# Normalising the residual on GpSimd instead of VectorE, and a later place for two loads, in a fused attention and feed-forward layer

## What was changed

Subtracting the mean and multiplying by the reciprocal deviation, in `ln2`, moves from VectorE to GpSimd (`ln2_subtract`) in slices 1 to 3, two operations for each of the 8 chunks through the two halves of `ta`; VectorE keeps the four operations of the rounding. `ln2_rstd` moves from key tile 26 to 22 and `ln2` from phase 13 to 11. The loads of the next pair's keys and values, so far issued at the head of a pair, ahead of everything else there, are issued from the loop over phases, at phases 1 and 12, in slices 1 to 3.

```diff
--- before.py
+++ after.py
@@ -152,7 +152,7 @@
     def store_v(p):
         sp.dma_start(out=t["Vd"][p], in_=t["vres"][p]).then_inc(S[f"s_v{p % 2}"], 16)
 
-    def load_kv(n):
+    def load_k(n):
 
         if n == NP:
             for par in range(2):
@@ -161,6 +161,8 @@
             sp.wait_ge(S["s_v1"], 16 * 3)
         sp.wait_ge(S["qk"], (n - 1) * NKT)
         sp.dma_start(out=t["kb"][n % 2], in_=t["Kd"][n % NP]).then_inc(S[f"l_k{n % 2}"], 16)
+
+    def load_v(n):
         sp.wait_ge(S["av"], (n - 1) * NPH)
         sp.dma_start(out=t["vb"][(n + 1) % 2], in_=t["Vd"][n % NP]).then_inc(S[f"l_v{(n + 1) % 2}"], 16)
 
@@ -203,8 +205,9 @@
                     sp.wait_ge(S["s_v0"], 16)
                     sp.wait_ge(S["av"], NPH)
                     sp.dma_start(out=t["vb"][0], in_=t["Vd"][7]).then_inc(S["l_v0"], 16)
-            if NP <= n + 1 < NPAIR:
-                load_kv(n + 1)
+            if n + 1 == NP:
+                load_k(NP)
+                load_v(NP)
             if n >= 2:
                 sp.wait_ge(S["resid"], n - 1)
             sp.dma_start(out=t["xo"][n % 2], in_=t["x_own"][p * 128:(p + 1) * 128, s * SW:(s + 1) * SW]
@@ -223,6 +226,10 @@
                     load_w2(s - 1, u)
                     load_mask(s - 1, u)
             for i in range(NPH):
+                if n + 1 < NPAIR and i == 1:
+                    load_k(n + 1)
+                if n + 1 < NPAIR and i == 12:
+                    load_v(n + 1)
                 for fs, u in units_ending(n * NPH + i):
                     if u + W1R < NU1:
                         load_w1(fs, u + W1R)
@@ -275,6 +282,18 @@
             g.wait_ge(S["psq"], n - s)
             g.tensor_tensor(t["accq"], t["accq"], t["psq"], ALU.add).then_inc(S["acc"], 1)
 
+    def ln2_subtract(s):
+
+        g.wait_ge(S["rstd2"], s + 1)
+        for ch in range(NP):
+            x = t["ta"][ch % 2]
+            if ch >= 2:
+                g.wait_ge(S["xq"], s * NP + ch - 1)
+            g.tensor_tensor(x, t["resid"][s % 2][:, ch * SW:(ch + 1) * SW], t["m2"], ALU.subtract
+                            ).then_inc(S["sub"], 1)
+            g.wait_ge(S["sub"], 2 * (s * NP + ch) + 1)
+            g.tensor_tensor(x, x, t["r2"], ALU.mult).then_inc(S["sub"], 1)
+
     def store_w(j):
         g.wait_ge(S["wq"], j + 1)
         g.dma_start(out=t["wq_piece"][j], in_=t["wo"][j % 2]).then_inc(S[f"s_w{j % 2}"], 16)
@@ -295,6 +314,8 @@
                     store_w(p * 8 + j)
             else:
                 for i in range(NPH):
+                    if p == 0 and i == 9:
+                        ln2_subtract(s - 1)
                     for fs, u in ffn_units_after(n * NPH + i):
                         if u >= NU1:
                             store_y(fs, u - NU1)
@@ -412,16 +433,13 @@
                                ).then_inc(S["auxev"], 1)
 
     def ln2(s):
-        r = t["resid"][s % 2]
-        v.wait_ge(S["rstd2"], s + 1)
         if s:
             v.wait_ge(S["ffn"], (s - 1) * NU + NU1)
         for ch in range(NP):
             b = ch % 2
             x, y, z = t["ta"][b], t["tb"][b], t["tc"][b]
             cols = slice(ch * SW, (ch + 1) * SW)
-            done(own(v.tensor_tensor(x, r[:, cols], t["m2"], ALU.subtract)))
-            done(own(v.tensor_tensor(x, x, t["r2"], ALU.mult)))
+            v.wait_ge(S["sub"], 2 * (s * NP + ch) + 2)
             round4(x, t["xq"][:, cols], y, z).then_inc(S["xq"], 1)
         v.wait_ge(S["xq"], (s + 1) * NP)
 
@@ -479,7 +497,7 @@
                     wpiece(p * 8 + W_PHASES.index(i))
                 if s and p == 0 and i == 9:
                     ln2_stats(s - 1)
-                if s and p == 0 and i == 13:
+                if s and p == 0 and i == 11:
                     ln2(s - 1)
                 if s:
                     for fs, u in ffn_units_after(n * NPH + i):
@@ -578,7 +596,7 @@
         for p in range(NP):
             for kt in range(NKT):
                 k = (s * NP + p) * NKT + kt
-                if s and p == 0 and kt == 26:
+                if s and p == 0 and kt == 22:
                     ln2_rstd(s - 1)
                 a.wait_ge(S["qk"], k + 1)
                 if k >= NE:
@@ -880,7 +898,7 @@
         names = ["init", "l_c", "dve", "act", "stat", "rstd", "norm_a", "norm_p", "nmr", "tp", "kt_ev", "ktp", "kev", "s_v7",
                  "murow", "mups", "kcent", "qk", "exp", "av", "ev_nd", "ev_sm", "resid", "acc", "psq", "lnsum", "auxev", "rstd2", "xq", "hq", "ffn",
                  "wq", "masked", "yout",
-                 "t_d", "t_x", "t_ax", "t_z", "t_q", "t_y", "t_ao"]
+                 "sub", "t_d", "t_x", "t_ax", "t_z", "t_q", "t_y", "t_ao"]
         for i in range(2):
             names += [f"s_k{i}", f"s_v{i}", f"l_k{i}", f"l_v{i}", f"l_w{i}", f"s_w{i}", f"l_w2{i}",
                       f"l_mk{i}", f"l_xo{i}", f"s_y{i}"]
```

## The program it belongs to

```python
def _L0_attn_ref(x):                       # x is layernormed, (2, 8192, 1024)
    xh = x.reshape(B, T, H, hd)            # H = 16 heads of 64
    x_centered = xh - jnp.mean(xh, axis=1, keepdims=True)
    corr = jnp.einsum('bthd,bThd->bhtT', x_centered, x_centered)
    corr = jax.nn.softmax(corr, axis=-1)
    return jnp.einsum('bhtT,bThd->bthd', corr, xh).reshape(B, T, D)

def _L0_ffn_ref(x, w1, b1, w2, b2):        # q(x, e, m) rounds to e exponent and m mantissa bits
    h = q(jnp.einsum('bsd,hd->bsh', q(x, 4, 3), q(w1, 4, 3)) + q(b1, 4, 3), 5, 10)
    h = jax.nn.relu(h)
    y = q(jnp.einsum('bsh,dh->bsd', q(h, 4, 3), q(w2, 4, 3)) + q(b2, 4, 3), 5, 10)
    return jnp.where(keep, y / 0.8, 0)     # keep: a fixed mask

x = x + _L0_attn_ref(_layernorm(x))
x = x + _L0_ffn_ref(_layernorm(x), w1, b1, w2, b2)
```

## Where the time went without the edit

| what | before |
|---|---|
| median of 3 runs | 2372.51 us |
| lowest run | 2372.12 us |
| profiled execution, its time | 2371.02 us |
| profiled execution, span of the slowest core | 2369.5 us |
| PE busy | 2140.9 us (90%) |
| ACT busy | 2102.7 us (89%) |
| DVE busy | 1419.9 us (60%) |
| POOL busy | 239.9 us (10%) |
| load of `kb`, issue to landing, median | 10.2 us |
| load of `vb`, issue to landing, median | 13.6 us |

### Profiler output for the unedited kernel

One profiled execution on the slowest core, in us unless ns is written; L12 is line 12 of the kernel. 1 busy time (PEld: TensorE's weight loads), 2 busy tenths in 40 slices (PEclk: granted clock), 3 DMA queues, 4 the chain that ended last, 5 costly groups with the idle time before them and its releaser, 6 DMA issues.

```text
span 2369.5 us, 53906 instructions; the slowest of 8 cores (2357.4 to 2369.5 us)
## 1 busy us (share of the span) xinstructions
PE 2140.9 (90%) x19104; PEld 624.1 (26%) x19104; DVE 1419.9 (60%) x1903; ACT 2102.7 (89%) x2257; POOL 239.9 (10%) x266
## 2 busy tenths in 40 slices
PE   3678999998789999999999999999899999998496
PEld 0122233332222222222222222222222222222133
DVE  6757888887686665333586665222777663223683
ACT  3479999999989999999989999999899999998371
POOL 3410111111100000000000000000000000000200
PEclk8789999999999999999999999999999999999698
DMA  9946555656623221333333332333233323322134
GB/s 284 315 153 196 180 183 182 183 183 219 192 90 101 92 87 67 126 125 125 114 128 108 112 108 97 107 109 107 95 119 112 112 99 121 112 69 67 40 111 133
DMA packets 62129, 311.81 MB, mean 132 GB/s; under 512 B 8112, under 2 KB 12208, under 8 KB 47536
## 3 DMA queue, kind: packets, MB, share of 16 engines
q1 hardware_dynamic: 53424, 281.10, 37.3%
q0 software_dynamic: 8448, 27.27, 2.9%
HBM read 249.61 MB, written 58.72 MB: 130 GB/s over the span
## 4 chain that ended last, share of the span: by engine, by line
PE 48%; ACT 26%; DVE 11%; issue 7%; DMA 6%; ACTq 1%; POOL 0%; DVEq 0%; SPq 0%; POOLq 0%
ACT e L586 25%; PE aux L737 16%; PE sc L662 14%; PE nd L696 12%; PE sm L705 5%; DMA w1t<-w1q 2%; DMA xb<-x_tok 2%; DVE st L341 1%; DVE den L395 1%; DVE tc L328 1%; DVE tz L505 1%; DVE ta L424 1%; DVE tb L322 1%; DVE xq L329 1%; ACT vall L566 1%
## 5 line engine op out<-in xcount | busy, mean ns | idle before, releaser
L586 ACT ACTIVATE e<-sc 128x1024 bf16<-128x1024 f32 x2048 | 1970.3, 1021 | 77.5 <-PE sc L662 59.2
L662 PE MATMUL sc<-kb 64*128 64x512 bf16 x4096 | 804.0, 388 | 69.1 <-ACT e L586 51.3
L696 PE MATMUL nd<-e,vb 128*32 128x512 bf16 x6400 | 496.4, 387 | 1.0 <-ACT e L586 1.0
L662 PEld LDWEIGHTS sc<-kb 64*128 64x128 bf16 x4096 | 205.2, 92 | 867.9 <-issue 867.6
L705 PE MATMUL sm<-e,ones 128*32 128x512 bf16 x4096 | 401.8, 382 | 0.0
L737 PE MATMUL aux<-xq,w1t 128*128 128x512 bf16 x1024 | 299.1, 392 | 55.2 <-DVE xq L506 22.9
L737 PE MATMUL aux<-hq,w2t 128*128 128x512 bf16 x1024 | 285.5, 383 | 2.6 <-DVE hq L506 1.4
L379 DVE COPY num<-nd 128x512 f32<-128x512 f32 x32 | 22.1, 692 | 270.2 <-PE sm L705 270.2
L452 DVE TENSOR_SCALAR ta<-aux,b2q 128x512 f32<-128x512 f32 x24 | 18.0, 749 | 236.8 <-PE aux L737 236.1
L696 PEld LDWEIGHTS nd<-e,vb 128*32 128x32 bf16 x6400 | 97.0, 94 | 184.1 <-issue 184.1
L705 PEld LDWEIGHTS sm<-e,ones 128*32 128x32 bf16 x4096 | 111.3, 97 | 118.1 <-issue 11.2
(11 more groups left out here) (87 smaller groups left out, 1381.9 us busy)
## 6 DMA issues: line engine op xcount, KB each, us to landing
vb<-Vd SPq DMA_DIRECT2D x25, 2048.0 KB, 13.6
kb<-Kd SPq DMA_DIRECT2D x24, 2048.0 KB, 10.2
xb<-x_tok SPq DMA_DIRECT2D x16, 2048.0 KB, 11.4
wl<-w_piece SPq DMA_DIRECT2D x64, 512.0 KB, 4.0
w1t<-w1q SPq DMA_DIRECT2D x128, 256.0 KB, 2.6
w2t<-w2q SPq DMA_DIRECT2D x32, 1024.0 KB, 5.1
Kd<-kb SPq DMA_DIRECT2D x8, 2048.0 KB, 9.4
Vd<-vall SPq DMA_DIRECT2D x7, 2048.0 KB, 14.9
```

What stands on the lines that cost most here:

```text
L586: a.activation(t["e"][k % NE], t["sc"][k % 2], AF.Exp, bias=t["shift"], scale=1.0).then_inc(S["exp"], 1)
L662: ins = te.matmul(t["sc"][k % 2][:, h * SW:(h + 1) * SW], kb[rows, kt * 128:(kt + 1) * 128], kb[rows, s * SW:(s + 1) * SW], start=True, st ...
L696: te.matmul(t["nd"][c:c + 32, :], vb[:, kt * 128 + c:kt * 128 + c + 32], e[:, h * SW:(h + 1) * SW], start=(kt == 0), stop=(kt == NKT - 1), ...
```

## Forecast, written ahead of the run

It took TensorE's starving and clock loss around the first pairs of slices 1 to 3 as decisive: gains of 9 to 18 and perhaps 2 us against a 16 to 30 us loss, 5 to 10 us slower; 2380 us, between 2366 and 2394.

## On the chip

The edit cost 0.65% of the run time.

The changed kernel takes 2389.59 us (median) against 2373.03 us before in the same runs: a ratio of 1.0065, with a 95% interval of 1.005 to 1.008, so about 16 us slower. The profiled execution has a span of 2386.0 us on its slowest core, with PE at 90%, ACT at 88% and POOL at 13%.

A forecast was written before the change was run, and what follows sets the result against it.

The forecast's parts named there:

- The queue: First pairs of slices 2 and 3: next pair's keys and values stand behind SyncE's wait for the second mask, coming late.
- The size of the loss: Late keys and values and the falling clock in slices 2 and 3: 8 to 15 us a slice, 16 to 30 us.
- keys were forecast 3 to 8 us late: Pairs after the first of slices 2 and 3: keys 3 to 8 us later than TensorE needs them.
- values were forecast some 4 us late: Same pairs: values come some 4 us later than TensorE needs them, after the late keys.
- The gain from the norm: First pairs of slices 1 to 3: less starving and low clock, 3 to 6 us a slice, 9 to 18 in all.
- the estimate of 3.5 to 4.2 us for a chunk: Norm chain, two GpSimd operations per chunk alongside VectorE: 3.5 to 4.2 us a chunk, last chunk 2 to 6 us sooner.
- The w1 loads: Weight loads that no longer queue behind 4 MB of keys and values: a gain of perhaps 2 us.
- the sum of 5 to 10 us slower: Whole kernel: norm and w1 gains against the queue's loss give 5 to 10 us slower.

## Afterwards

### Why the prediction was right

The kernel became 0.65% slower, 2389.59 us against 2373.03, because the keys and values of the next pair stood behind a wait in SyncE's queue in the first pairs of slices 2 and 3 and came too late: TensorE waited 16.4 us for keys in these two places. With the change kept whole but these loads put back at the head of the first pair of each slice, the kernel took 2362.68 us, a ratio of 0.9966 to the kernel before; with the loads alone moved, it took 2394.4 us, a ratio of 1.0094.

*The queue.* The prediction read from the queue of the kernel before that SyncE is held, in those two pairs, by the second mask until VectorE has made the last output of the old slice, 3.5 us before the next pair begins, and that the loads would now stand behind that. That is what happened: the mask went out at 1204.74 us, the keys at 1205.16, and TensorE, which ran out of work at about 1208 us, went on at 1216.67. It waited 8.7 us there and 7.7 in slice 3 for keys, and 1.9 us in both for values. The mask goes out 4.8 us behind the last chunk of the norm, so it came no sooner than the chain of chunks let it. Slice 1 has no such wait, because its first two masks need no older output: there the loads went out at 633 us, early in its first pair.

*The size of the loss.* Forecast were 8 to 15 us a slice. Between the change and the same kernel with the loads at the head of first pairs lie 1.0%, some 23 us or 12 a slice. The waits themselves are 18.3 us; 6 us at a clock of 0.53 behind the first of them show where more went. Keys took 11.3 us to land, with the values and soon the keys of the pair after in flight beside them; the seven loads of keys in the later pairs of slice 1, each well ahead of the values, took 7.9 us (the median). The parts came out less well than their sum: keys were forecast 3 to 8 us late and came 8.7 and 7.7 us late, values were forecast some 4 us late and came 1.5 and 0.3 us late, so two errors in part cancelled, which was luck.

*The gain from the norm.* This term was too large: 9 to 18 us were forecast, and with the norm on GpSimd and the loads as before the kernel gained 0.17% (interval 0.04 to 0.3%), about 4 us. On the profiled cores the pairs that open slices 1 to 3 were 7.6 us shorter together, and the pairs behind two of them 3.7 us longer. The step that failed is the estimate of 3.5 to 4.2 us for a chunk; it measured 4.50 us, more than the 4.32 us that VectorE took alone. So the last chunk, forecast 2 to 6 us sooner, landed 1.4 us sooner, though the chain began 3.9 us sooner. The prediction had the cause, that GpSimd's operations stretch VectorE's, but counted too little of the overlap as waiting, where nearly the whole of it is. A VectorE operation that begins at 1170.97 us, inside one of GpSimd that ends at 1172.00, ends at 1172.29 instead of after 0.43 us; the next begins at 1172.39, and GpSimd's second, to 1173.43, holds it to 1173.97. The engines take turns, and with two halves of `ta` GpSimd also waits for VectorE before each chunk from the third on (2.02 us before the third). Moving two of six operations therefore made the chain no faster: its eight chunks took 37.1 us instead of 34.7. The gain came from the earlier start: with that alone and every operation on VectorE the kernel took 2364.34 us, a ratio of 0.995, the pairs that open slices 1 to 3 were 4.4 to 5.4 us shorter each, and the clock stayed at 1.00 through the stretch where it falls to 0.50 in the kernel before and with GpSimd in the chain. So the 3 to 6 us a slice that the prediction put on a chain that ends sooner fit one that does end 3.9 us sooner; this chain did not.

The Trainium skill's page "SBUF — State Buffer", section "Who interferes with whom", says that a VectorE instruction with two SBUF inputs, or one in a 2-port mode, contends with a GpSimd instruction that reads SBUF, and that the later of the two blocks until the first is done. The trace agrees: operations of 0.69 and 0.43 us last 1.58 and 1.32 us and end 0.54 and 0.29 us after GpSimd's, about 0.15 us less than they take alone. Its page "Perfetto Trace Analysis", section "Optimizing Scalar/DVE Operations", warns that moving work between these two may not help; the runs agree, 2368.76 us with the move and the earlier start, 2364.34 us with the start alone.

*The w1 loads.* Forecast was a gain of perhaps 2 us from weights that no longer queue behind 4 MB. In the traces TensorE's waits for w1 go from 7.5 us to none on the slowest core; on the eight cores of the execution before they range from 0 to 7.5 us, with a median of 3, and with the change all eight have none. With the norm on GpSimd, moving the loads in all but the first pairs took the kernel from 2368.76 to 2362.68 us, but the intervals (0.997 to 0.9996 and 0.9943 to 0.999) overlap, so the size is open.

So the sum of 5 to 10 us slower came out as 16 because the gain was overrated, not because the loss was misjudged: a loss of some 23 us stands against a gain of 0.34%, 8 us, which the change keeps when the first pairs' loads go back to the head; 11 to 20 us were forecast for norm and w1 loads together. That GpSimd's share in the chain makes the loss larger is not shown: the loads alone lost more (0.94%) than the change (0.65%), and there the last chunk landed 1.4 us later, and the mask with it. The earlier start without GpSimd, together with the loads moved in all but the first pairs, was not run.

### What to carry to other kernels

A load's place in a queue's program order is its earliest time: before moving one, read every semaphore wait that now stands ahead of it, in each iteration and not only in the usual one, because here two pairs of 24 decided the time. Before moving work from VectorE to GpSimd, look in the trace for a place where both already run: where operations of 0.69 us took 1.58 there, as here, the two took turns, and the move freed nothing on the path. Starting this chain 3.9 us earlier was worth 0.5% by itself; with a third of its operations moved to the other engine besides, 0.17%.

### What the runs showed of the hardware

A gap of 8.7 us on TensorE costs more than itself: the granted clock is 0.72 over the window of the gap and 0.53 over the 6 us after it, and 1.00 again in the next window, to 1240 us. The pair of the gap and the next one together took 12.2 us longer than with the loads at the head, against 10.2 us of waits for keys and values.

That GpSimd suffers in turn was not expected: an operation begun while VectorE was running, at 1170.41 us, took 1.59 us, where the one at 1162.82 us, with VectorE idle, took 1.25.
